# Storing attention key and query parts per head parity in stack order, with two 96-partition loads per stack, and ordering constants given by chunk

## The diff under test

The DRAM copies of the parts get one area per head parity, with six slots of 16 rows in the order of the stack's partitions. Each split result is stored by four transfers (two parities, main and second half) from every second partition, and the two or three parts that both halves use are written twice. The stack's fixed rows move to its outer ends, partitions 0 to 15 or 112 to 127, so that all 96 product rows are neighbours, and one transfer per parity loads them. The scheduler's constants get new values, for 19 kinds one per chunk, and its model gets new transfer counts and some more dependencies. The arithmetic is unchanged.

```diff
 def fixed_row(e, main):
-    return HALF if half_row(e, main) else HALF - FIXED_ROWS
+    return P - FIXED_ROWS if half_row(e, main) else 0
 def product_row(e, main):
-    return HALF + FIXED_ROWS if half_row(e, main) else 0
+    return HALF if half_row(e, main) else FIXED_ROWS
...
 LATER = {
-    "mode": -100, "k": 800, "q": 1100, "v": 400, "split": -500, "evacuate": -1100, "store": 350, "k_load": 1250,
...
+    "load": -150, "rest_rows": 6300, "prepare": -102900, "magnitude": -11900, "total": -121900, "ternary": -10600, "k": -12400,
+    "q": -52800, "v": (-65150, -115050, -51150, -28100), "evacuate": (-28100, -52300, -60600, -50750),
+    "split": (-12700, -12650, -71650, -50), "store": (-450, -1250, 6850, 14950), "k_load": (-25700, 3000, 4250, -64200),
+    "q_load": (-62200, 3500, -32100, -58800), "x_load": -1900, "strips": (-33900, 150, 300, 350),
...
     def later(name):
         last = "_last" if name[0] in FINISH and name[-1] >= FIRST_CARRIED else ""
-        return later_ns.get(name[0] + last, 0)
+        ns = later_ns.get(name[0] + last, 0)
+        return ns[stage(name)] if name[0] in STAGED else ns
...
-    scr_q = nc.dram_tensor("q_parts", (KC, STORED, D, H // KC // 2, 2, TQ), BF16, kind="Internal").ap()
+    scr_q = nc.dram_tensor("q_parts", (KC, 2, 2 * PARTS, D, H // KC // 2, TQ), BF16, kind="Internal").ap()
...
             for e in range(2):
-                window = slice(HALF, HALF + 2 * FIXED_ROWS) if half_row(e, False) else slice(HALF - 2 * FIXED_ROWS, HALF)
+                window = slice(P - 2 * FIXED_ROWS, P) if half_row(e, False) else slice(0, FIXED_ROWS)
...
+            def store_by_rows(dst, src, main_at, rest_at, sem):
+                for e in range(2):
+                    rows = dst[e].rearrange("s d h t -> (d h) s t")
+                    for main, at in ((True, main_at), (False, rest_at)):
+                        slot = (product_row(e, main) - FIXED_ROWS) // D
+                        sp.dma_start(rows[:, slot:slot + PARTS], src[e:P:2, at:at + PARTS]).then_inc(sem, 16)
...
                 if name[0] == "k":
-                    dst = scr_k[name[2]].rearrange("s d h e t -> (d h e) s t")[:, :, c * CH:(c + 1) * CH]
-                    sp.dma_start(dst, parts[:, u]).then_inc(parts_stored[u], 16)
+                    store_by_rows(scr_k[name[2]][..., c * CH:(c + 1) * CH], parts[:, u], K_MAIN_AT, K_REST_AT, parts_stored[u])
...
-                    rows = src[:, :, :, e].rearrange("s d h t -> (s d) h t")
-                    for main, at in ((True, main_at), (False, rest_at)):
-                        row = product_row(e, main)
-                        sp.dma_start(stack[row:row + PARTS * D, e], rows[at * D:(at + PARTS) * D]).then_inc(sem, 16)
+                    rows = slice(FIXED_ROWS, P - FIXED_ROWS)
+                    sp.dma_start(stack[rows, e], src[e].rearrange("s d h t -> (s d) h t")).then_inc(sem, 16)
```

More of the change, by code:

```diff
@@ L146 @@
 LATER = {
-    "mode": -100, "k": 800, "q": 1100, "v": 400, "split": -500, "evacuate": -1100, "store": 350, "k_load": 1250,
[L148 to L153, removed]
+    "load": -150, "rest_rows": 6300, "prepare": -102900, "magnitude": -11900, "total": -121900, "ternary": -10600, "k": -12400,
+    "q": -52800, "v": (-65150, -115050, -51150, -28100), "evacuate": (-28100, -52300, -60600, -50750),
+    "split": (-12700, -12650, -71650, -50), "store": (-450, -1250, 6850, 14950), "k_load": (-25700, 3000, 4250, -64200),
+    "q_load": (-62200, 3500, -32100, -58800), "x_load": -1900, "strips": (-33900, 150, 300, 350),
+    "reduce": (-41800, -34700, -112500, -7150), "maximum": (-12100, -750, -108100, -24450),
+    "max_split": (-13750, -10550, -83750, 1450), "turn": (-14700, 250, 250, -8900), "max_copy": (-49300, -25450, -72750, -66600),
+    "max_load": (-3650, -3050, 10950, 6050), "copy_out": (-44650, -73000, -120200, -26050), "turn_out": (350, -122300, 250, 500),
+    "divide": (-5350, -57150, -34300, -98100), "scores": (300, 400, 350, 350), "exp": (-9200, -56500, -22000, -650),
+    "values": (350, 450, 350, 350), "residual_bias": 2000, "residual_load": -64500, "y_turn": 450, "y_copy": -28350, "y": 400,
+    "h_turn": 350, "h_copy": -10250, "f": 350, "add": -51700, "deviation": 600, "normalise": -16100, "result_store": -37400,
+    "y_turn_last": -19850, "y_copy_last": 35700, "carry_last": 60000, "y_last": -92900, "h_turn_last": 15400,
+    "h_copy_last": 32800, "f_last": 21550, "add_last": 68200, "normalise_last": 7650, "mode": -50,
 }
@@ L198, in mode, with stage @@
     return MODE.get(name[0], "single")
+STAGES = NCH
+STAGED = ("strips", "reduce", "maximum", "max_split", "turn", "max_copy", "max_load", "scores", "exp", "values", "copy_out",
+          "turn_out", "divide", "v", "evacuate", "split", "store", "k_load", "q_load")
+def stage(name):
+    kind, first = name[:2]
+    if kind in ("v", "k_load", "q_load"):
+        return first
+    if kind in ("evacuate", "split", "store"):
+        return name[2]
+    if kind in ("strips", "reduce"):
+        return UNITS[STRIP_PAIRS[first][0]][0]
+    if kind in ("scores", "exp", "values"):
+        return UNITS[TILES[first if kind == "values" else SCORES[first][0]][0]][0]
+    return UNITS[first][0]
 def work():
@@ L234, in work @@
             engine = split_engine(name)
-            task(("split", *name), engine, 1900 if engine == "dve" else 3350, [("evacuate", *name)])
-            task(("store", *name), "sp", 2200 if name[0] == "k" else 2500, [("split", *name)], count=1 if name[0] == "k" else 2)
+            earlier = [y for y in SPLITS[:w] if split_engine(y) == engine][-1:]
+            task(("split", *name), engine, 1900 if engine == "dve" else 3350, [("evacuate", *name)] + [("split", *y) for y in earlier])
+            task(("store", *name), "sp", 2600 if name[0] == "k" else 2900, [("split", *name)], count=4 if name[0] == "k" else 8)
         for v in range(2):
@@ L239, in work @@
         for o in range(KC):
-            task(("k_load", c, o), "sp", 3500, [("store", "k", c, o)], count=4)
-            task(("q_load", c, o), "sp", 2100, [("store", "q", c)], count=4)
+            task(("k_load", c, o), "sp", 2700, [("store", "k", c, o), ("rest_rows", c)], count=2)
+            task(("q_load", c, o), "sp", 1500, [("store", "q", c), ("rest_rows", c)], count=2)
     for p, (u, t, s, j) in enumerate(STRIP_PAIRS):
@@ L256, in work @@
         task(("maximum", u), "dve", 110, [("reduce", x, 1) for x in mine] + ([("max_split", u - 1)] if u else []))
-        task(("max_split", u), "pool" if pool_splits_max(u) else "dve", 1010 if pool_splits_max(u) else 730, [("maximum", u)] + ([("turn", u - 1)] if u else []))
+        task(("max_split", u), "pool" if pool_splits_max(u) else "dve", 1010 if pool_splits_max(u) else 730, [("maximum", u)] + ([("turn", u - 1)] if u else [])
+             + ([("rest_rows", NCH - 1)] if pool_splits_max(u) else []))
         task(("turn", u), "pe", 54, [("max_split", u)], ring=[(("turn", u), ("max_copy", u))])
@@ L261, in work @@
         task(("copy_out", u), "act", 270, [("values", LAST_TILE[u])] + ([("turn_out", u - 2)] if u >= 2 else []))
-        task(("turn_out", u), "pe", 215, [("copy_out", u), ("load", "others")], ring=[(("turn_out", u), ("divide", u))])
-        task(("divide", u), "dve", 500, [("turn_out", u)] + ([("y_turn", QT * (c - 1) - 1)] if c >= 2 else []))
+        task(("turn_out", u), "pe", 215, [("copy_out", u), ("load", "others")] + ([("turn_out", u - 1)] if u else []), ring=[(("turn_out", u), ("divide", u))])
+        task(("divide", u), "dve", 500, [("turn_out", u)] + ([("divide", u - 1)] if u else []) + ([("y_turn", QT * (c - 1) - 1)] if c >= 2 else []))
     for m, (n, at, cols, pieces) in enumerate(SCORES):
@@ L383, in stores_up_to @@
 def stores_up_to(w):
-    return sum(2 if SPLITS[y][0] == "q" else 1 for y in range(w % BUFFERS, w + 1, BUFFERS))
+    return sum(8 if SPLITS[y][0] == "q" else 4 for y in range(w % BUFFERS, w + 1, BUFFERS))
 def key_order(share):
@@ L445, in build @@
 def build(nc, io):
-    scr_q = nc.dram_tensor("q_parts", (KC, STORED, D, H // KC // 2, 2, TQ), BF16, kind="Internal").ap()
-    scr_k = nc.dram_tensor("k_parts", (KC, STORED, D, H // KC // 2, 2, T), BF16, kind="Internal").ap()
+    scr_q = nc.dram_tensor("q_parts", (KC, 2, 2 * PARTS, D, H // KC // 2, TQ), BF16, kind="Internal").ap()
+    scr_k = nc.dram_tensor("k_parts", (KC, 2, 2 * PARTS, D, H // KC // 2, T), BF16, kind="Internal").ap()
     with ExitStack() as ctx:
@@ L521, in build @@
         k_in, q_in = m.sems("k_stack_loaded", NCH * KC), m.sems("q_stack_loaded", NCH * KC)
-        STACK_LOADS = 16 * 2 * 2
+        STACK_LOADS = 16 * 2
         max_step, max_in = m.sem("max_steps"), m.sems("max_rows_loaded", 2)
@@ L640, in store_parts, with load_all_rows @@
                 if name[0] == "k":
-                    dst = scr_k[name[2]].rearrange("s d h e t -> (d h e) s t")[:, :, c * CH:(c + 1) * CH]
-                    sp.dma_start(dst, parts[:, u]).then_inc(parts_stored[u], 16)
```

(16 more changed lines are left out.)

## The program it belongs to

```python
q, k, v = split(x @ W_attn + b_attn)            # heads of 16 columns
att = q @ k.T / sqrt(D) / temperature
att = att + slopes[h] * (key - query)           # ALiBi
att = where(key <= query, att, -inf)
y = softmax(att) @ v
x = layernorm(x + y @ W_proj + b_proj)
scale = max(mean(abs(W_ffn)), 1e-5)
x = layernorm(x + x @ (clip(round(W_ffn / scale), -1, 1) * scale).T)
```

## The kernel as it stood

| | before |
|---|---|
| median of 3 runs | 312.48 us |
| the profiled execution, its time and its span | 313.8 us, 312.0 us |
| busy: TensorE / VectorE / ScalarE / GpSimd | 89% / 74% / 60% / 23% |
| chain that ended last: PE / VectorE / issue / DMA / SyncE's queue | 57% / 18% / 7% / 7% / 7% |
| DMA bytes: read from DRAM, written | 15.86 MB, 7.34 MB |

### Its profile

One profiled execution on the slowest core, in us unless ns is written; L12 is line 12 of the kernel. 1 busy time (PEld: TensorE's weight loads), 2 busy tenths in 40 slices (PEclk: granted clock), 3 DMA queues, 4 the chain that ended last, 5 costly groups with the idle time before them and its releaser, 6 DMA issues.

```text
span 312.0 us, 7788 instructions; the slowest of 8 cores (305.6 to 312.0 us)
## 1 busy us (share of the span) xinstructions
PE 276.8 (89%) x2798; PEld 148.7 (48%) x2798; DVE 231.4 (74%) x544; ACT 187.3 (60%) x378; POOL 71.2 (23%) x129
## 2 busy tenths in 40 slices
PE   7995696979989899999988999999999999999972
PEld 6652353536535445555544445444444454453551
DVE  7673668558698898949999898998988988531052
ACT  1763045635265667677656767757666767789820
POOL 8649515061232111135121010011001000110031
PEclk9998599979999999999999999999999999999998
DMA  5989847698985710005820000000000000000000
GB/s 143 257 227 180 241 101 166 112 258 200 186 150 128 143 35 4 2 1 157 171 48 20 3 0 3 3 3 1 2 3 0 3 3 1 2 19 19 0 20 34
DMA packets 29381, 23.80 MB, mean 76 GB/s; under 512 B 2976, under 2 KB 28192, under 8 KB 29344
## 3 DMA queue, kind: packets, MB, share of 16 engines
q1 hardware_dynamic: 29344, 23.31, 32.3%
HBM read 15.86 MB, written 7.34 MB: 74 GB/s over the span
## 4 chain that ended last, share of the span: by engine, by line
PE 57%; DVE 18%; issue 7%; DMA 7%; SPq 7%; ACT 2%; POOL 1%; POOLq 0%; DVEq 0%; ACTq 0%
PE p_out L812 16%; PE p_score L788 16%; PE p_ring L763 9%; DVE strip_max L1046 6%; PE p_ring L821 4%; DVE strip_max L1049 4%; PE p_ring L743 4%; SPq L657 3%; DVE unused L1057 3%; DMA x_keys_t<-in_x_t 3%; DMA x<-in_x 2%; DMA w_qk<-in_w_qk 2%; PE p_ring L861 2%; PE p_ring L737 2%; PE p_score L792 2%
## 5 line engine op out<-in xcount | busy, mean ns | idle before, releaser
L934 ACT ACTIVATE probs<-p_score 128x512 f32<-128x512 f32 x272 | 143.2, 600 | 38.9 <-PE p_score L788 26.4
L788 PE MATMUL p_score<-q_stack,k_stack 128*128 128x256 bf16 (+3 forms) x640 | 88.4, 259 | 1.7 <-DMA q_stack<-max_t 1.7
L1046 DVE TENSOR_REDUCE strip_max<-p_ring 128x2 f32<-128x1024 f32 x68 | 81.6, 1220 | 11.0 <-PE p_ring L763 10.4
L1057 DVE CUSTOM_DVE_ANT_0 unused<-p_ring,late_strip 128x256 bf16<-128x256 f32 (+1 forms) x128 | 64.7, 552 | 17.2 <-PE p_ring L763 16.6
L812 PE MATMUL p_out<-probs,v_ext 128*17 128x256 f32 (+3 forms) x1280 | 76.7, 353 | 0.8 <-ACT probs L934 0.6
L788 PEld LDWEIGHTS p_score<-q_stack,k_stack 128*128 128x128 bf16 x640 | 52.7, 98 | 36.0 <-ACT probs L934 16.1
L763 PE MATMUL p_ring<-k_stack,q_stack 64*128 64x512 bf16 (+1 forms) x320 | 56.6, 367 | 11.2 <-DVE strip_max L1057 2.8
L763 PEld LDWEIGHTS p_ring<-k_stack,q_stack 64*128 64x128 bf16 x320 | 16.1, 93 | 52.3 <-issue 16.4
L1049 DVE TENSOR_REDUCE strip_max<-p_ring 128x1 f32<-128x512 f32 x56 | 35.9, 681 | 6.7 <-PE p_ring L763 6.7
L812 PEld LDWEIGHTS p_out<-probs,v_ext 128*17 128x17 f32 x1280 | 26.5, 97 | 28.1 <-ACT probs L934 12.4
L587 POOL CAST max_parts<-neg_max 128x8 bf16<-128x8 f32 x12 | 2.3, 189 | 124.4 <-DVE neg_max L1068 124.4
(11 more groups left out here) (76 smaller groups left out, 239.3 us busy)
## 6 DMA issues: line engine op xcount, KB each, us to landing
k_stack<-k_parts SPq DMA_DIRECT2D x32, 192.0 KB, 6.5
k_parts<-parts SPq DMA_DIRECT2D x8, 512.0 KB, 5.5
q_stack<-q_parts SPq DMA_DIRECT2D x32, 96.0 KB, 4.4
x_keys_t<-in_x_t SPq DMA_DIRECT2D x4, 512.0 KB, 7.4
q_parts<-parts SPq DMA_DIRECT2D x8, 256.0 KB, 4.5
k_stack<-in_k_fixed SPq DMA_DIRECT2D x8, 128.0 KB, 4.2
x<-in_x SPq DMA_DIRECT2D x4, 256.0 KB, 4.5
out<-normed SPq DMA_DIRECT2D x8, 128.0 KB, 2.1
```

Source lines behind the costliest of these rows:

```text
L788: mm = pe.matmul(p_score[slot][:, at:at + cols], k_stack[:, e, jj, i * P:(i + 1) * P], q_stack[:, e, c, jj, q0:q0 + cols], start=True, sto ...
L934: act.activation(probs[n % PROB_SLOTS][:, first:first + cols], p_score[m % SCORE_SLOTS][:, 0:cols], ACT.Exp).then_inc(exp_done, 1)
L1046: dve.tensor_reduce(maxima.rearrange("p e n -> p (e n)"), p_ring[:, low:high + 1], AX.X, ALU.max).then_inc(strips_free, 2)
L1057: dve.tensor_tensor_reduce(unused[len(diagonals) % len(unused)][:, 0:width], p_ring[:, SLOT[item], 0:width], late_strip[:, CH - width:], 1 ...
```

## Measured

Slower: a run takes 2.3% more time than it did.

The changed kernel takes 319.89 us (median of 4 runs, 318.7 to 321.55) beside 312.62 us for the kernel before (4 runs). The ratio is 1.0227, with a 95% interval of 1.0175 to 1.0278: it is slower by 7.3 us, just outside the predicted range. In some executions, whatever the kernel, the cores show a lower granted clock and the time is longer; the medians here hold such executions, while the ratios and intervals leave them out (of five executions with the new order alone they use two, and its profile is of one left out).

A forecast was written before the change was run, and what follows sets the result against it. The prediction took TensorE to bound the long second part, and SyncE's queue and the transfers the early stretches. It summed 312.5 + 2 (transfers) - 1 (wider loads) - 4 (new order) = 309.5 us, range 301 to 319 us.

The forecast's parts named there:

- TensorE bounds the late stages and the room lies early: From 200 to 250 us TensorE is busy 48.27 of 50 us; room lies at 20 to 40 and 60 to 80 us.
- the queue gains nothing net: SyncE's queue, per chunk: eight fewer loads save about 4.5 plus 3 us, twelve more stores cost about 7 us.
- the transfers cost 2 us and the wider loads give 1 back: Chunks 0 and 1: 768 KB more stored per chunk, some 2 us showing; loads over 96 partitions landing sooner win 1 us.
- the new order wins 4 us by moving work into TensorE's early gaps: TensorE idles about 11 us in the two early stretches; new constants move independent work there, winning 4 us.
- The way to the other side: Stores delay both early chunks' first strips by 3.6 us, gaps stay unfilled: about 320 us; slower by over 2% had 0.17.

## Review

### Why the prediction was wrong

The prediction was 309.5 us, a gain of 3 us; the kernel took 319.89 us, a loss of 7.3.

The main cause, as the changed kernel stands: the new order starts chunk 0's strips, and with them the exponentials, late. The first exponential comes at 73.0 us instead of 48.3 (medians of the cores), and from 40 to 80 us TensorE is busy for 22.8 us of 40 at 0.56 and 0.59 of the full clock, where the kernel before has 32.8 us at 1.00 and 0.91. The order does this without the layout: with the old layout and the new order the first exponential came at 74.0 us, TensorE was busy for 22.2 us of those 40, and the kernel was 1.6% slower (0.6 to 2.7), which is 5.1 of the 7.3 us.

The layout is a second cause, and the order hides most of it. Put alone into the kernel before, in its old order, it took 326.02 us beside 312.72: 13.3 us, or 4.2%. It makes the store phase on SyncE's single queue more than twice as long, ahead of the loads that everything waits for. Under the new order the kernels with the new and with the old layout were 2.3% and 1.6% slower, and the intervals overlap: what the layout costs there, some 2 us, is not clear of the noise. So putting back one half alone does not bring the old time back, and the loss cannot be shared out by adding the halves.

- *That TensorE bounds the late stages and the room lies early* was right. From 200 to 250 us it is busy 48.89 us of 50 after the change and 48.27 before; the loss is early.
- *That the queue gains nothing net, about 7 us more for a chunk's stores and as much less for its loads,* was wrong by some 2 us in the old order. In the part of chunk 3 that stands together (its queries and the second half of its keys), with the layout alone, nine more store issues cost 5.77 + 2.53 - 0.94 - 0.36 = 7.0 us, where twelve had been put at 7. Six fewer load issues saved 6.02 + 2.43 - 2.58 - 1.19 = 4.7 us, where eight had been put at 7.5. That part lost 2.3 us of queue time.
- *That the transfers cost 2 us and the wider loads give 1 back* is one of the two steps that failed: in the old order the layout cost 13.3 us. The sum by totals missed the place. The stores stand ahead of the first load, so chunk 0's stores held the queue for 10.4 us instead of 4.8, and the first strip came at 35.0 us instead of 29.9 (medians of the cores). The same queue carries the row maxima: at chunk 2 one of them was loaded after 19.4 us of stores and loads instead of 16.1; TensorE waited 2.6 us for it, and its granted clock was 0.50 from 93 to 103 us. The wider load gave nothing back there: on the profiled cores the first strip waited 8.2 us for a query load, before 2.4. That under the new order the layout costs about as little as predicted is luck: it hides in a wait of the order, which the prediction did not have. There chunk 0's first load leaves 2.2 us later than with the old layout, but the last of its eight issues ends 2.7 us earlier than the last of sixteen.
- *Both the issues and the bytes count.* With the old layout, the old order and each store only cut in four, the kernel took 323.06 us, 3.2% more. With half again the bytes in 8 store issues per chunk it took 319.92 us, 2.4% more. The two add up to more than the layout's 4.2%; both kept the 16 load issues per chunk that the layout halves, and they share four of the store issues.
- *That the new order wins 4 us by moving work into TensorE's early gaps* is the other step that failed. It filled the first gap (16.44 us busy from 20 to 40 us, before 12.97) and opened a larger one behind it: from 20 to 80 us TensorE is busy for 39.3 us in all, before 45.7. The order puts chunk 1's stores and chunk 2's projections ahead of chunk 0's strips, which then start at 45.4 us, and at 45.1 with the old layout. With the old layout it loses 5.1 us. On top of the new layout it wins 6.1 us, 326.02 to 319.89, but that this is near 4 is luck: the gain lies later, from 80 to 200 us, where TensorE is busy for 114.2 us after the change and for 108.3 with the layout alone.
- *The way to the other side*, that the longer stores delay the early strips by 3.6 us in each of two chunks and the order finds nothing for the gaps, about 320 us, had the time, by luck, and the direction. The strips were delayed by 15.5 us, mainly by the order, which did find work and paid for it with the start.

The run in which chunk 0's loads were put first, in the changed kernel, tells why the start can't simply be mended: 321.75 us, nothing won. ScalarE then waited 5.1 us for buffers that chunk 1's stores had to free, and TensorE 7.7 us for ScalarE. With the projections spread between the strips as well it took 325.49 us: its first strip came 7.1 us earlier than in the changed kernel, but its first exponential 6.8 us later, and the time was 5.6 us longer. So among the kernels with the new layout and the new order the time goes with the exponentials' start, and not with the strips'.

What stays open: which part of the new order costs the 1.6%, since both edits to its start gave nothing back, so that the late start is the cost is read from the matching stretches and from the run with the later exponentials, not from an edit that mends it; and how much of the bytes' cost is without the four issues that came with them.

### What to carry to other kernels

Price a change of transfers by the queue of the engine that issues them, and by what stands ahead of the first thing that is waited for, not by the total of issues saved and added. A cheaper load does not pay for a dearer store that has to go before it. Where a change brings a layout and an order together, run each with the other's old half: here both halves were slower alone, and their costs overlapped. An order that fills an early gap with later work has to be judged by what it puts off as well, here the first exponential.

### What was not expected of the hardware

The time of an issue on SyncE's queue did not go by its bytes. Key stores of 512, 384 and 128 KB from 128 partitions took 0.45, 0.49 and 0.45 us each (medians, in three kernels), and one of 192 KB from every second partition 0.62 us; loads of 48 and of 96 partitions took 0.59 and 0.60 us. The same issue could take longer: in the kernel before, eight key loads took 8.95 us in one stretch, 1.1 us each, and four took 2.43 us in another, 0.6 us each. The Trainium skill, "DMA: Bandwidth & Descriptors", section "Issuing engines are not separate DMA queues", calls the time to initiate a DMA usually small beside the DMA itself. For one transfer the trace agrees, with 0.45 us to issue a key store cut in four and 2.4 us until it landed; on a single queue the issues add up, and cutting all stores in four, with the same bytes, cost 3.2%.

A load of 384 KB over 96 partitions landed in 6.3 us, one of 192 KB over 48 in 6.5 us (medians, each in its own kernel). In the same new order the loads took 6.3 us over 96 and 4.9 us over 48, so whether the wider load is the better one is not settled.

While TensorE waited for loads and then ran strips with nothing between them, its granted clock was 0.50, the level of 1.2 GHz, and the work behind paid for it: 16 matmuls of the value projection took 6.26 us at 61 us, and 3.62 us at 14 us, where the granted clock was 1.00. Two stretches of the changed kernel (columns as in the stretches above):

```profile
46.00:61.00 15.00, 7.87 (x32) 2.13 (x32) 13.94 (x59) 0.00 (x0) 6.84 (x6) 0.50 1.04 238
61.00:67.00 6.00, 5.94 (x16) 4.79 (x16) 2.77 (x14) 0.65 (x2) 0.00 (x0) 0.56 0.87 197
```

The Trainium skill, "TensorE: Matmul & The Clock Gate", section "What's actually happening", says that the throttled state is the default and that activity releases it. This trace agrees: the granted clock stayed at 0.50 from 46 to 61 us, with TensorE busy for 7.87 us of 15, and was 0.97 from 66 to 69.5 us, behind the value projection, which had kept TensorE busy for 5.94 us of 6.
